# Order of the loads and place of small work in three attentions of a four-layer kernel

### What does this kernel compute?

```python
# L1: scores = q @ k.T / 16;  scores = where(mask == 0, -1e9, scores);   mask (2, 512, 1024) int32
# L2: scores = q @ k.T / 4;   scores = where(mask, -1e15, scores);       mask (2, 512, 1024) bool
# L3: scores = q @ k.T / 8
x = x + softmax(scores) @ v @ Wo (+ bo)
# L3 network: the shared expert, ahead of the eight routed ones
g, u = split(x @ shared_gate_up.T, 2);  out = (silu(g) * u) @ shared_down.T
```

### What was edited?

- The loads of L1: the weights for the projections come ahead of keys and values; the mask is loaded in two halves, one for each batch, in the norm's block, each behind that batch's keys; each load of keys, values and mask has a semaphore of its own.
- L2: the mask's first half gets a buffer of its own and is loaded in the norm's block; the second half stays where it was. The eight passes that turn the mask into biases move from ahead of the query take to behind it.
- L3: the shared expert's up weights are loaded in the norm's block, the down weights as before in the first phase. The high and low parts are made a tile a phase in the fourteen middle phases (at an offset from the loop's register), with the last tile of each in the last phase. GpSimd's low parts stand behind its second spread.

```diff
+            def parts(self, down, t):
+                raw, both, wide = (self.down_raw, self.down, D) if down else (self.up_raw, self.up, self.wide)
+                names = "p t d -> p (t d)" if down else "p t k m c -> p (t k m c)"
+                return [v[:, bass.ds(t * wide, wide)] for v in [raw] + [part[:].rearrange(names) for part in both]]
...
-            def high(self, act, lo, hi):
-                for n in range(lo, hi):
-                    if n % self.tiles == 0:
-                        act.wait_ge(self.loaded[n // self.tiles], 16)
-                    raw, part, _ = self.parts(n)
-                    nc.scalar.copy(part, raw).then_inc(self.high_made, 1)
+            def high(self, act, down, t):
+                act.wait_ge(self.down_loaded if down else self.up_loaded, 16)
+                raw, high, _ = self.parts(down, t)
+                nc.scalar.copy(high, raw).then_inc(self.high_made, 1)
...
+            def low(self, pool, down, t):
+                pool.wait_ge(self.high_made, 2 * t + (down + 1))
+                pool.sem_inc(spare, 1)
+                raw, high, low = self.parts(down, t)
+                nc.gpsimd.tensor_tensor(low, raw, high, ALU.subtract).then_inc(self.low_made, 1)
...
+                if att.mask == "select":
+                    mraw = [sb(f"{nm}_mraw{b}", [P, TTB, SK], I32, own) for b in range(B)]
+                if att.mask == "add":
+                    mraw = [sb(nm + "_mraw0", [P, TTB, SK], U8, own), xn[:, 0:TTB, :].bitcast(U8)]
...
                     if att.parted:
                         load_wqk(sp, 0)
-                    if att.given and not att.packed:
-                        for b in range(B):
-                            sp.dma_start(K[:, b, :, :], k_second[b]).then_inc(kv_loaded[b], 16)
-                            sp.dma_start(V[:, b, :, :], v_second[b]).then_inc(kv_loaded[b], 16)
-                    elif att.given:
+                    if att.given and att.packed:
                         load_k(sp, 0, 0)
                         load_v(sp, 0, 0)
                     if not (att.given and att.packed):
                         load_w(sp, 0)
+                    if att.given and not att.packed:
+                        for b in range(B):
+                            sp.dma_start(K[:, b, :, :], k_second[b]).then_inc(k_loaded[b], 16)
+                            load_mask(sp, b)
+                            sp.dma_start(V[:, b, :, :], v_second[b]).then_inc(v_loaded[b], 16)
+                    if att.mask == "add":
+                        load_mask(sp, 0)
...
-                    if att.mask:
-                        for b in range(B):
-                            sp.dma_start(mraw[:, b * TTB:(b + 1) * TTB, :],
-                                         a[nm + "_mask"][b].rearrange("(j p) s -> p j s", p=P)).then_inc(mask_loaded, 16)
+                    if att.mask == "add":
+                        load_mask(sp, 1)
...
                             if split and kind == "first":
-                                split.load(sp)
+                                split.load_down(sp)
...
-                            if split and kind == "last":
-                                split.high(act, 4 * i, 4 * i + 4)
+                            if split and kind == "mid" and i == 2:
+                                split.high(act, ph[2] - 1, ph[1])
+                            if split and kind == "last" and i < 2:
+                                split.high(act, i, G - 1)
...
-                    if att.mask == "add":
-                        dve.wait_ge(mask_loaded, 16 * B)
-
-                        for j in range(B * TTB):
-                            nc.vector.tensor_scalar(mbias[:, j, :], mraw[:, j, :], 0.0, -1e15,
-                                                    ALU.not_equal, ALU.mult).then_inc(mask_made, 1)
-                        dve.wait_ge(mask_made, B * TTB)
...
                     for n, f in enumerate(att.projections):
                         if f[0] in dve_takes:
                             take(f, n + 1, 0)
+                        if att.mask == "add" and n == 0:
+                            for j in range(B * TTB):
+                                if j % TTB == 0:
+                                    dve.wait_ge(mask_loaded[j // TTB], 16)
+                                nc.vector.tensor_scalar(mbias[:, j, :], mraw[j // TTB][:, j % TTB, :], 0.0, -1e15,
+                                                        ALU.not_equal, ALU.mult).then_inc(mask_made, 1)
+                            dve.wait_ge(mask_made, B * TTB)
...
-                        if split and ph[0] == "last":
-                            split.low(pool, 0, 8)
                         spread(count(ph, 2, 1))
-                        if split and ph[0] == "last":
-                            split.low(pool, 8, 16)
+                        if split and ph[0] == "mid":
+                            split.low(pool, ph[2] - 1, ph[1])
+                        for down in range(2) if split and ph[0] == "last" else ():
+                            split.low(pool, down, G - 1)
...
         attention(Attention("L3", scale=1 / 8, bias=False, mask=None, fills=GIVEN, given=True, **PAIRS), "n6",
-                  split=split)
+                  early=split.load_up, split=split)
```

More of the change, by code:

```diff
@@ L350, in __init__ @@
                 self.down = [sb_above(name + "_down" + part, [hid, tiles, D], F32R, own) for part in ("_high", "_low")]
[L351 to L357, removed]
@@ L358, in __init__ @@
-                self.high_made, self.low_made = sem(name + "_w_high"), sem(name + "_w_low")
[L360 to L369, removed]
@@ L371, in high @@
-            def high(self, act, lo, hi):
-                for n in range(lo, hi):
-                    if n % self.tiles == 0:
-                        act.wait_ge(self.loaded[n // self.tiles], 16)
-                    raw, part, _ = self.parts(n)
-                    nc.scalar.copy(part, raw).then_inc(self.high_made, 1)
[L378 to L382, removed]
+                self.wide, self.hid = KT * mats * hid, hid
@@ new lines, in __init__ @@
+                self.up_raw = ctxT[:].rearrange("p k t -> p (k t)")
+                self.down_raw = xn[0:hid].rearrange("p j d -> p (j d)")
+                self.up_loaded, self.down_loaded = sem(name + "_up_loaded"), sem(name + "_down_loaded")
+                self.high_made, self.low_made = sem(name + "_w_high"), sem(name + "_w_low")
+            def parts(self, down, t):
+                raw, both, wide = (self.down_raw, self.down, D) if down else (self.up_raw, self.up, self.wide)
+                names = "p t d -> p (t d)" if down else "p t k m c -> p (t k m c)"
+                return [v[:, bass.ds(t * wide, wide)] for v in [raw] + [part[:].rearrange(names) for part in both]]
@@ new lines, in load_up, with load_down @@
+            def load_up(self, sp):
+                sp.dma_start(self.up_raw[:, 0:self.tiles * self.wide],
+                             a[self.name + "_up"][0].rearrange("p t k m c -> p (t k m c)")).then_inc(self.up_loaded, 16)
+            def load_down(self, sp):
+                sp.dma_start(self.down_raw, a[self.name + "_down"][0].rearrange("p t d -> p (t d)")
+                             ).then_inc(self.down_loaded, 16)
+            def high(self, act, down, t):
+                act.wait_ge(self.down_loaded if down else self.up_loaded, 16)
+                raw, high, _ = self.parts(down, t)
+                nc.scalar.copy(high, raw).then_inc(self.high_made, 1)
@@ L405, in attention @@
                 if att.given and not att.packed:
-                    kv_loaded = [shared(f"att_kv_loaded{b}") for b in range(B)]
+                    k_loaded = [shared(f"att_k_loaded{b}") for b in range(B)]
+                    v_loaded = [shared(f"att_v_loaded{b}") for b in range(B)]
                     K = sb(nm + "_K", [P, B, ncc, SK], F32, own)
@@ L435, in load_v, with load_mask @@
                                  ).then_inc(v_loaded[b], 16)
+                mask_loaded = [shared(f"att_mask_loaded{b}") for b in range(B)]
+                if att.mask == "select":
+                    mraw = [sb(f"{nm}_mraw{b}", [P, TTB, SK], I32, own) for b in range(B)]
+                if att.mask == "add":
+                    mraw = [sb(nm + "_mraw0", [P, TTB, SK], U8, own), xn[:, 0:TTB, :].bitcast(U8)]
+                def load_mask(sp, b):
+                    sp.dma_start(mraw[b][:], a[nm + "_mask"][b].rearrange("(j p) s -> p j s", p=P)
+                                 ).then_inc(mask_loaded[b], 16)
                 def first_of_all(sp):
@@ L499, in attention @@
                 if att.mask == "add":
-                    mraw = xn[:].bitcast(U8)
                     mbias = sb(nm + "_mbias", [P, B * TTB, SK], BF16, own)
                 if att.mask == "select":
-                    mraw = sb(nm + "_mraw", [P, B * TTB, SK], I32, own)
                     keep = sb(nm + "_keep", [P, SK], F32, own)
@@ L512, in attention @@
```

(11 more changed lines are left out.)

### What did one profiled run look like?

The page is one execution under the profiler, slowest core; times in us unless marked ns, Lnnn a source line. Parts: engine busy times, 40 slices in busy tenths (PEclk is TensorE's granted clock), DMA queues, the critical chain, the costliest instruction groups (busy, mean ns, idle before and its releaser), DMA issues. The chain is left out here.

```text
span 2354.4 us, 40962 instructions
## 1 busy us (share of the span) xinstructions
PE 2071.0 (88%) x14282; PEld 1577.6 (67%) x14283; DVE 1244.8 (53%) x2342; ACT 975.4 (41%) x1778; POOL 321.0 (14%) x360
## 2 busy tenths in 40 slices
PE   5999999999799696689999968758999999889994
PEld 3777777776688465456566646545767766779994
DVE  5555565555222365468677763145666765641111
ACT  3554544454332223256565642244555555211110
POOL 1111111110200200001010001021211213020002
PEclk9999999999999797889999998879999999899997
DMA  2400000002722800100000006322111110242311
GB/s 71 134 11 10 10 10 10 5 8 113 253 76 74 308 7 3 48 9 2 11 2 9 3 22 199 121 88 88 51 42 45 47 47 14 94 170 78 118 63 60
DMA packets 92722, 149.16 MB, mean 63 GB/s; under 512 B 11563, under 2 KB 68787, under 8 KB 88371
## 3 DMA queue, kind: packets, MB, share of 16 engines
q1 hardware_dynamic: 64984, 116.59, 14.7%
q10 hardware_dynamic: 23808, 20.98, 2.6%
q0 software_dynamic: 3840, 10.49, 1.4%
HBM read 103.33 MB, written 44.70 MB: 63 GB/s over the span
## 5 line engine op out<-in xcount | busy, mean ns | idle before, releaser
L754 PE MATMUL psum<-ident,L_prob 128*128 128x128 f32 x3136 | 427.8, 280 | 47.0 <-ACT L_probT L969 37.0
L754 PEld LDWEIGHTS psum<-ident,L_prob 128*128 128x128 f32 x3136 | 354.4, 143 | 159.9 <-ACT L_prob L905 81.8
L1037 DVE TENSOR_REDUCE L_negmax<-psum 128x1 f32<-128x1024 f32 x256 | 301.6, 1220 | 256.8 <-PE psum L711 256.8
L905 ACT ACTIVATE L_prob<-psum,L_negmax 128x1024 f32<-128x1024 f32 x256 | 283.5, 1111 | 286.5 <-DVE L_negmax L1037 286.5
L726 PE MATMUL psum<-L_probT,L_V 128*64 128x256 f32 (+2 forms) x3200 | 349.6, 389 | 9.3 <-ACT L_probT L969 9.3
L711 PE MATMUL psum<-L_K,L_Q 64*128 64x512 f32 (+1 forms) x2048 | 294.8, 416 | 15.2 <-ACT L_prob L905 7.8
L1185 DVE COPY L_probT<-psum 128x512 f32<-128x512 f32 x392 | 252.7, 685 | 79.4 <-PE psum L754 73.2
L726 PEld LDWEIGHTS psum<-L_probT,L_V 128*64 128x64 f32 (+2 forms) x3200 | 188.8, 131 | 140.8 <-issue 71.4
L969 ACT COPY L_probT<-psum 128x512 f32<-128x512 f32 x392 | 210.6, 584 | 137.1 <-PE psum L754 135.1
L711 PEld LDWEIGHTS psum<-L_K,L_Q 64*128 64x128 f32 (+1 forms) x2048 | 181.4, 188 | 78.2 <-issue 35.2
L905 ACT ACTIVATE L_prob<-L_prob,L_negmax 128x1024 f32<-128x1024 f32 x128 | 147.6, 1153 | 156.8 <-DVE L_negmax L1057 156.8
(11 more groups left out here) (352 smaller groups left out, 2723.3 us busy)
## 6 DMA issues: line engine op xcount, KB each, us to landing
L3f_up_sb<-in_L3f_up SPq DMA_DIRECT2D x8, 1888.0 KB
k_ahead<-ahead_stage ACTq DMA_DIRECT2D x32, 256.0 KB, 3.7
L0f_up_sb<-in_L0f_up SPq DMA_DIRECT2D x8, 1024.0 KB
v_ahead<-values_stage ACTq DMA_DIRECT2D x32, 256.0 KB, 3.5
L_k_raw<-k_ahead SPq DMA_DIRECT2D x16, 512.0 KB, 3.5
L_V<-v_ahead SPq DMA_DIRECT2D x16, 512.0 KB, 3.3
L_mraw<-in_L_mask SPq DMA_DIRECT2D x2, 2048.0 KB, 19.1
ctxT<-in_L3f_down SPq DMA_DIRECT2D x4, 944.0 KB
```

The costliest lines, as they stand in the source:

```text
L754: last = nc.tensor.transpose(TR[i][:, j * P:(j + 1) * P], prob[:, s % att.probs, kt * P:(kt + 1) * P], ident[:])
L905: nc.scalar.activation(prob[:, s % att.probs, :], src, ACT.Exp, bias=negmax[:, s:s + 1], accum_out=sums[:, s:s + 1]).then_inc(prob_ready, 1)
L1037: nc.vector.tensor_reduce(negmax[:, s:s + 1], SPAN[s % 2], AX_X, ALU.max, negate=True).then_inc(max_ready, 1)
```

### What were the times without the change?

| what | value |
| --- | --- |
| time, median of 3 (range) | 2358.49 us (2356.11 to 2366.22) |
| profiled execution: time, span | 2356.16 us, 2354.4 us |
| TensorE busy: matmul, weight load | 2071.0 us (88%), 1577.6 us (67%) |
| VectorE, ScalarE, GpSimd busy | 1244.8, 975.4, 321.0 us |
| mean granted TensorE clock | 0.939 |
| L1's attention block opens | at about 805 us |
| L2's attention block opens | at about 976 us |
| L3's attention block, opens and ends | at about 1553 us and 2006 us |

### What happened to the run time?

The kernel now needs 1.1% less time.

The changed kernel takes 2334.38 us (median of four runs, 2332.59 to 2336.75) against 2358.51 us of the kernel before (four runs, 2356.11 to 2366.22). The ratio is 0.9892, with a 95% interval of 0.9863 to 0.9921. The profiled execution of after took 2335.36 us, with a span of 2333.6 us, 20.8 us less than before.

A forecast was written before the change was run, and what follows sets the result against it. Where the change acts, TensorE was taken to be held up by loads and other engines' small work at three attentions' edges. L1 10 + L2 7 + L3 4 = 21 us off 2358.5 gave 2337 us, range 2331 to 2346.

The forecast's parts named there:

- L1, weights first: Start of L1's attention: query projection's weights load ahead of keys and values, leaving TensorE only the norm's end; some 6 us go.
- L1, mask ahead of the scores: L1's attention: mask lands before the scores, so VectorE's two passes fit ahead of them; first masked pass gains about 4 us.
- L2: Start of L2's attention: mask passes behind the query take run beside the key products; about 7 us of TensorE's idling go.
- L3, the end: End of L3: splitting a piece a phase frees GpSimd for the last spread of reciprocals; about 4 us of TensorE's idling go.
- L3, the earlier load of the shared expert's up weights: L3's norm block: the load is queued behind what L3 needs first; no gain or cost in the sum.
- L3, the pieces in the middle phases: L3's middle phases: the new pieces land on ScalarE, which waits 2.35 us for the maxima there; counted as free.
- the way to a slower kernel: L3's fourteen middle phases: pieces delay GpSimd or ScalarE 2 us a phase, 28 us in all, giving 2365 us; slower chance 0.02.

### Why was the prediction right in its sum, and where its steps missed?

The main cause of the measured gain is that TensorE waits less at the edges of three of the attentions (the second to the fourth, L1 to L3), and that the products behind these waits run at the higher clock. Between the two traces L1 gained 5.2 us at its start (4.2 us up to the first masked pass, 1.0 us in the products behind it), L2 5.6 us up to its first biased pass, L3 2.3 us in its first phases and 6.2 us at its end: 19.3 of the 20.8 us that the span lost. VectorE waited for mask loads in L1 and L2, and TensorE behind it; L3's waits were for a load of keys and for GpSimd. The forecast was 21 us; the medians differ by 24.1 us.

- **L1, weights first: 6 us forecast, 0.3 us measured. This step failed.** The prediction held that with the weights ahead of the keys only the end of the norm would be left for TensorE to wait for, and it left out what the issuing of the moved loads takes. The weights landed in time, but the loads that moved into the norm's block kept SyncE issuing until 808.3 us, and the attention's block opened at 810.8 us, where the norm's last copy had ended at 804.8 us. With L1's two feed-forward loads moved out of the norm's block the query products started 5.7 us earlier, at the higher clock, and the first masked pass 9.3 us earlier (7.0 to 10.8 us against the four runs that kept them there). The gain that was forecast is there, and the order of the loads alone did not reach it.
- **L1, mask ahead of the scores: 4 us forecast, 4.0 us measured up to the first masked pass, and 1.0 us behind it.** VectorE's wait of 6.54 us for the mask became one of 2.66 us for the scores, and the first masked pass comes 3.8 us behind the start of the score products instead of 7.8 us. The prediction left out that TensorE stood idle 3.14 us behind the late mask and then ran the next score products at a granted clock of 0.83, in 5.01 us instead of 3.60 us. In the five runs of the changed code the time from the first masked pass to the third is 9.53 or 9.54 us, and 10.48 us before. No run put the mask loads back alone. The last 1.7 us of L1's 6.9 us are luck: they lie at its end, where the products behind a wait of 1.5 us ran at a lower clock in the trace of before (0.66 against 1.00). No edit acts there, and in one of the five runs of the changed code the end was as slow.
- **L2: 7 us forecast, 5.6 us measured at the start and 7.1 us over the stretch (5.2 to 7.6 us by the four runs with this code); the size was nearly right, the reason only in part.** The prediction gave all of it to the place of the mask passes, and TensorE's wait ahead of the key products did fall from 7.81 to 0.92 us. But with the passes put back ahead of the query take, the mask's first half still loaded early, the first biased pass lost only 1.7 to 2.9 us; the early load alone gives 4.0 us. What the place alone would give was not run. The passes were also taken to cost nothing behind the take. There three of them meet GpSimd's work and all eight take 8.2 us instead of 4.9 us, which delays the first value take; TensorE waits 2.16 us for it, and in this trace the value products that follow ran at the lower clock (3.50 us, not 2.05 us).
- **L3, the end: 4 us forecast, 6.2 us measured.** The mechanism held: with the splitting put back into the last phase the wait for the last spread of reciprocals came back at 4.41 us, and L3 took 5.7 us more. The term was too small, because the products behind that wait ran at the lower clock (granted 0.50 to 0.80 against 1.00): 7.3 us before, 5.2 us now.
- **L3, the earlier load of the shared expert's up weights: forecast as free, worth 2.3 us between the traces.** The prediction looked only at what would be queued behind the load in its new place, not at what was queued behind it in the old one. There the keys of a later phase stood behind 2.8 MB; ScalarE waited 10.42 us for them, and 6.25 us after the change. With the load put back the wait was 10.59 us and L3 took 3.0 us more (3.0 to 5.3 us against the three runs with the load moved and L3 otherwise the same).
- **L3, the pieces in the middle phases: free, as forecast.** Two phases take 51.84 us before and 51.85 us after, so the way to a slower kernel, 2 us a phase, did not come about.

That the sum came out is luck: the misses cancel. The first step gave 5.7 us too little and L2's start 1.4 us too little; against that stand 1.0 us more from L1's mask, 4.5 us more from L3, and the 1.7 us at L1's end that no edit explains. The network behind L2 takes 1.7 us more in after, and as much or more in each of the four other runs of the changed code; no edit acts there, and its cause was not found. L2's phases behind its start took 1.5 us less, within the spread of the runs with the same code.

### What carries over to other kernels?

Before loads are moved into an earlier block, add up what their issuing takes when much is queued already, and see which engine ends the block last: the load that is wanted first may land in time behind a block that does not open. When a load leaves a queue, look at what stood behind it there. And price a wait of TensorE with the lower clock of the products behind it: here these gave 2 us beside a wait of 4 us, and 3.6 us beside one of 6 us.

### What did the runs show of the hardware that was not expected?

- **Issuing a load took SyncE 0.43 us in most places and 3.5 us in a few.** In L1's norm the first loads took 0.43 us each to issue; the second values' load took 3.46 us, the two of the feed-forward weights 3.50 and 2.17 us, all of 1 MB, while the DMA engines ran at 410 to 425 GB/s (805 to 820 us). By their sizes some 8 MB had been issued ahead of the first of these within 5 us. With the feed-forward loads moved out, the values' load still took 3.62 us. The amount that is queued does not decide alone: the mask's second half, 2 MB, took 0.49 us just ahead of the first of these. What does was not tested.
- **A load of 118 rows ran at an eighth of the rate.** DMA in slices of after, 1577 to 1606 us: busy share in tenths, GB/s, and the issues (KB, us to landing):

```profile
DMA  0014987111111111121111117991111110000000
GB/s 0 0 53 151 130 328 288 45 56 45 56 56 45 56 56 56 56 68 56 56 45 56 56 45 164 356 243 40 56 56 45 51 51 40 28 0 0 0 0 0
...
xn<-in_L3s_down SPq DMA_DIRECT2D x1, 944.0 KB
L_k_raw<-k_ahead SPq DMA_DIRECT2D x1, 512.0 KB, 22.7
```

  Most of the keys of 128 rows moves in a few slices, at up to 328 GB/s, but behind the down weights of 118 rows the last of them lands only after 22.7 us, and these weights move at about 50 GB/s with a tenth of the DMA engines' time. The Trainium skill, "DMA: Bandwidth & Descriptors", section "Why a DMA increments its semaphore by 16 and not by 1", says that a transfer is spread over the largest number of engines, up to 16, that divides the slowest dimension of both its source and its destination. For 118 rows that is 2, an eighth of 16; the trace agrees. The wait of 6.25 us that is left ends as the keys land, where that stream ends (1601.6 us). No run loaded these weights in another shape, so that the shape is the cause is argued, not shown.
- **VectorE and GpSimd held each other up.** Three mask passes of 0.68 us took up to 1.76 us beside GpSimd's three subtractions, and these 1.41 to 1.64 us instead of 1.26 us. The Trainium skill, "SBUF — State Buffer", section "Who interferes with whom", says that the two share one pair of memory ports, which `tensor_scalar` uses in some of its modes, and that whichever issues first has the pair for its whole instruction while the other waits. The durations here agree; in which mode the passes ran, no row shows.
